# A transformer block on eight cores: products of the identity by itself in five of TensorE's waits

### What does this kernel compute?

```python
ssg = jax.nn.silu(c) @ ada_w + ada_b
msa_shift, msa_scale, msa_gate, mlp_shift, mlp_scale, mlp_gate = jnp.split(ssg, 6, axis=-1)
h = modulate(_layernorm(x, ln1_w, ln1_b), msa_shift, msa_scale)
qkv = h @ qkv_w + qkv_b
scores = jnp.einsum('bhqd,bhkd->bhqk', q, k) / jnp.sqrt(jnp.float32(HD))
attn = jax.nn.softmax(scores, axis=-1)
a = jnp.einsum('bhqk,bhkd->bhqd', attn, v)
a = a.transpose(0, 2, 1, 3).reshape(B, L, D)
a = a @ proj_w + proj_b
x = x + msa_gate[:, None, :] * a
h = modulate(_layernorm(x, ln2_w, ln2_b), mlp_shift, mlp_scale)
h = jax.nn.gelu(h @ fc1_w + fc1_b, approximate=True)
h = h @ fc2_w + fc2_b
x = x + mlp_gate[:, None, :] * h
```

### What was edited?

A new helper multiplies the 128 x 128 identity by itself in fp32, `count` times, into the first 128 columns of a PSUM bank whose content is not needed then. TensorE runs it 30 times before the first transposes, 16 times after the condition's columns, 20 times before the first value projection of the last chunk, 20 times before the wait for the first row of maxima, and 10 times before the first fully connected layer, 96 in all. Nobody reads the products.

```diff
@@ output(u)
                     w = "kqv".index(kind)
                     inner = maxima_in_phase1(u)
+                    if (kind, c, i) == ("v", NCH - 1, 0):
+                        keep_busy(den_ps, 20)
                     first = KT if (1, 0) in inner else 0
@@
+            def keep_busy(dst, count):
+
+
+                for _ in range(count):
+                    nc.tensor.matmul(dst[:, 0:P], ident[:, :], ident[:, :], start=True, stop=True)
+
             pe.wait_ge(ident_done, 1)
+            keep_busy(ring_ps[0], 30)
             transposes(0)
             transposes(1)
             pe.wait_ge(rep_done, KT)
@@
+            keep_busy(mx_ps[0], 16)
             transposes(2)
             transposes(3)
             first_outputs(0, 0)
@@
             for s in range(NG):
+                if s == 0:
+                    keep_busy(den_ps, 20)
                 pe.wait_ge(m_loaded[s], 16)
@@ early_fc1(f)
                     pe.wait_ge(w1_lo_done, 1)
                     pe.wait_ge(norm_done, LAST + TT)
+                    keep_busy(f_bank(0), 10)
                     pe.wait_ge(h2_done, 2)
```

### What did one profiled run look like?

The page is one execution under the profiler, slowest core; times in us unless marked ns, Lnnn a source line. Parts: engine busy times, 40 slices in busy tenths (PEclk is TensorE's granted clock), DMA queues, the critical chain, the costliest instruction groups (busy, mean ns, idle before and its releaser), DMA issues.

```text
span 512.6 us, 6575 instructions; the slowest of 8 cores (503.6 to 512.6 us)
## 1 busy us (share of the span) xinstructions
PE 466.6 (91%) x2424; PEld 302.5 (59%) x2424; DVE 320.4 (63%) x534; ACT 227.8 (44%) x424; POOL 170.9 (33%) x143
## 2 busy tenths in 40 slices
PE   0689899999969699999999999999999977999997
PEld 0378687787757455544554445543343676888885
DVE  7459457878837587656776577644940749445333
ACT  1463424424310166555665476567775447232110
POOL 7210000001000067776676676778670100000000
PEclk9869899999998899999999999999999989999999
DMA  7928897945059411225044200008103960000002
GB/s 185 337 96 191 254 281 211 285 156 142 1 155 213 107 29 45 53 62 124 3 98 107 59 6 5 18 1 255 36 0 100 252 243 1 1 1 0 0 2 82
DMA packets 29016, 53.79 MB, mean 105 GB/s; under 512 B 2920, under 2 KB 2984, under 8 KB 28984
## 3 DMA queue, kind: packets, MB, share of 16 engines
q1 hardware_dynamic: 28984, 53.37, 37.9%
HBM read 41.72 MB, written 11.56 MB: 104 GB/s over the span
## 4 chain that ended last, share of the span: by engine, by line
PE 72%; DVE 12%; DMA 6%; ACT 3%; POOL 3%; issue 3%; SPq 0%; POOLq 0%; ACTq 0%; DVEq 0%
PE bank L597 13%; PE bank L555 11%; PE bank L672 10%; PE bank L663 10%; PE bank L814 9%; PE bank L800 7%; PE bank L682 5%; DVE mpart L1052 3%; POOL pair L341 3%; DMA k_dram<-st 2%; DMA qs<-mrow 2%; DMA ks<-k_dram 2%; PE bank L528 1%; ACT prob L932 1%; PE bank L629 1%
## 5 line engine op out<-in xcount | busy, mean ns | idle before, releaser
L1052 DVE TENSOR_REDUCE mpart<-bank 128x1 f32<-128x512 f32 x256 | 160.7, 682 | 72.7 <-PE bank L555 71.9
L341 POOL TENSOR_TENSOR pair<-prob 128x512 f32<-128x512 f32 x112 | 147.0, 1341 | 111.1 <-ACT prob L932 110.9
L932 ACT ACTIVATE prob<-bank 128x512 f32<-128x512 f32 x256 | 132.6, 616 | 83.9 <-PE bank L663 83.1
L555 PE MATMUL bank<-ks,qs 96*128 96x512 f32 x256 | 108.7, 433 | 9.9 <-DMA qs<-mrow 4.4
L663 PE MATMUL bank<-qs,ks 97*128 97x512 f32 x256 | 93.2, 413 | 1.0 <-ACT prob L932 0.6
L555 PEld LDWEIGHTS bank<-ks,qs 96*128 96x128 f32 x256 | 49.1, 193 | 55.0 <-issue 20.0
L672 PE MATMUL bank<-prob,vs 128*32 128x512 f32 x512 | 63.0, 598 | 0.7 <-ACT prob L932 0.5
L663 PEld LDWEIGHTS bank<-qs,ks 97*128 97x128 f32 x256 | 48.5, 192 | 23.0 <-ACT prob L932 12.1
L502 POOL TENSOR_TENSOR rstd<-var_eps,minus_half 128x1 f32<-128x1 f32 x20 | 11.5, 573 | 121.3 <-DVE var_eps L1011 121.3
L913 ACT ACTIVATE st<-bank,cols 128x512 fp32r<-128x512 f32 x20 | 13.8, 689 | 43.9 <-PE bank L597 36.9
L800 PE MATMUL bank<-h_hi,w_hi 128*128 128x512 f32 (+1 forms) x80 | 28.7, 359 | 4.0 <-DVE h_lo L1232 3.6
(11 more groups left out here) (131 smaller groups left out, 682.6 us busy)
## 6 DMA issues: line engine op xcount, KB each, us to landing
ks<-k_dram SPq DMA_DIRECT2D x48, 256.0 KB, 7.7
k_dram<-st SPq DMA_DIRECT2D x16, 512.0 KB, 7.0
w_raw<-in_fc_w SPq DMA_DIRECT2D x8, 1024.0 KB, 13.1
ada<-in_ada_w SPq DMA_DIRECT2D x6, 1024.0 KB, 11.9
x_in<-in_x SPq DMA_DIRECT2D x8, 512.0 KB, 8.8
qs<-q_dram SPq DMA_DIRECT2D x12, 256.0 KB, 7.6
q_dram<-st SPq DMA_DIRECT2D x4, 512.0 KB, 7.9
wk_raw<-in_qkv_w SPq DMA_DIRECT2D x2, 512.0 KB, 14.0
```

The lines of the kernel that those rows point to most:

```text
L341: engine.tensor_tensor(pair[pair_slot(s, p)][:, j, :], prob[2 * p % RING][:, j, :], prob[(2 * p + 1) % RING][:, j, :], ALU.add).then_inc(p ...
L555: nc.tensor.matmul(mx_ps[n % NBANK][:, :], qs[s % 3][0:STACK, j, q * P:(q + 1) * P], ks[s % 2][0:STACK, j, c * CH:(c + 1) * CH], start=Tru ...
L932: nc.scalar.activation(prob[kt % RING][:, j, :], score_bank(HG * n + j)[:, :], ACT.Exp, scale=SCALE).then_inc(exp_done, 1)
L1052: nc.vector.tensor_reduce(mpart[:, jq, c:c + 1], mx_ps[n % NBANK][:, :], AX_X, ALU.max).then_inc(mx_free, 1)
```

### What were the times without the change?

| | before |
|---|---|
| time, median of 3 runs | 516.33 us (515.85 to 519.38) |
| the profiled execution's own time | 514.38 us |
| span of its slowest core | 512.6 us |
| spans of the 8 cores | 503.6 to 512.6 us |
| mean granted clock of the 8 cores | 0.963 to 0.973 |
| PE busy | 466.6 us (91%) |
| PEld busy | 302.5 us (59%) |
| DVE busy | 320.4 us (63%) |
| ACT busy | 227.8 us (44%) |
| POOL busy | 170.9 us (33%) |
| chain that ended last | PE 72%, DVE 12%, DMA 6%, ACT 3%, POOL 3%, issue 3% |

### What was expected?

TensorE's chain was taken to be bound by waits for data and the low clock behind each. Gains of 4.9 us, less about 0.8 absorbed, gave 4.1 us and 512.2 us, range 508.8 to 516.6.

### Faster or slower?

New time over old: 0.9922, so faster.

The changed kernel takes 513.73 us (median of 9 runs, 510.55 to 514.93) where the kernel before took 517.04 us in the same sessions (9 runs, 515.85 to 519.38): ratio 0.9922, 95% interval 0.9901 to 0.9943. The two medians are 3.3 us apart; the ratio, 0.78% of 517.04, makes it 4.0 us (2.9 to 5.1).

The account below looks back on a forecast made before the run.

Parts of the forecast that it names:

- The first layer: At the first fully connected layer, 24 products on the chain take 4.60 us, two thirds slow: about 1.3 us won.
- The start: Before the first projections, the 30 products bring nothing as the clock is full; 1.4 us of 2.8 is won.
- The loss on the way: Of the 4.9 us summed over the kernel, about 0.8 us is absorbed by transfers and VectorE.
- The price of a product: In all five groups, each added product is two instructions of 0.13 us, up to 0.26 us on TensorE.
- The 20 before the values: Before the last value projections, 1.7 us is lost to the clock, less an overrun of 0.7: 1.0 us won.
- The 20 before the scores: At the scores, 1.9 us and a little before, less 0.5 for overrun and 0.4 for VectorE's maxima: 1.2 us won.
- The strongest way to the other side: At the start, 30 products at low clock take 16 us, delaying work 5 us; gains shrink to 2 us: 519.5 us.

### Why the forecast came out right, and which of its steps did not hold

The forecast was 4.1 us less, 512.2 us. Measured were 513.73 us: 3.3 us less by the medians, 4.0 us by the ratio, 0.9922 (0.9901 to 0.9943). When the same kernel ran again on another chip the ratio was 0.9959 (0.9934 to 0.9983), 2.1 us less, and that interval does not reach the forecast's 4.1. So the direction and the mechanism held on both chips, and the size only on the first.

**The main cause.** TensorE's granted clock fell to its lower level (1.2 of 2.4 GHz) behind waits of the chain, and products in three of them (before the last chunk's values, before the scores, before the first fully connected layer) keep it at 2.4 GHz; at the start they end its first low stretch sooner. The largest single share is that of the 10 products before the first fully connected layer: alone they gave a ratio of 0.9972 (0.9953 to 0.9990) and shortened the mean span of the eight cores by 2.0 us, and the stretch from that layer's first product to the fourth turn of tiles fell from 4.74 us in the mean of the cores to 2.97, with nothing taken back behind it (16.39 us before and 16.38 with them). Ten products of one column, which fill TensorE's time equally (2.29 against 2.40 us) but stream almost nothing, left the stretch at 4.48 us and the clock at 0.57 in the stretch of 4 us in which the first layer's products begin, where it was 1.00 with 128 columns. That separates the clock from the mere presence of instructions on TensorE.

**The first layer: right, and sized too small.** It was put at 1.3 us, from 24 products of 4.60 us, two thirds of them slow. That premise itself gives 1.5: 16 of them came every 0.21 us instead of every 0.12. The trace gives 1.8 us in the mean of the cores and 1.5 us on the core that was read: how many of the 24 products ran slowly differs between cores (4.44 to 5.24 us for the stretch), and the forecast took one core. That the fourth turn hangs on them and carries the gain on held exactly.

**The start: the right sum from the wrong products.** The forecast said that the clock is full before TensorE's first work, so that the 30 products bring nothing, and gave the 1.4 us there to the 16 behind them. Both halves are wrong. TensorE starts at the lower level: the identity products come 11 in 2 us at first and 20 in 2 us from 8 us on, while the recorded clock stands at 1.00 throughout. The condition's products took 3.64 us before and 1.92 after. The 30 bring 1.3 to 1.4 us to the start of the key projections (28.97 to 27.53 us in the mean of the cores): they quicken the condition's products, and everything on VectorE from there to the first projection's low part moves forward by 2.1 to 2.3 us on the cores read. The 16 do not do what they were credited with: the turn at 24 us still takes 1.12 us, and from 28 to 32 us the clock is 0.63. With them the first 48 key products took 7.5 us instead of 7.8 in the mean of the cores, so at most about 0.3 us is theirs there, where 1.4 was expected. The 30 and the 16 never ran apart; this division is read from traces. Without the other products the two groups gave a ratio of 0.9982 (0.9962 to 1.0001), and the mean span of the cores was 1.5 us shorter.

**The loss on the way: not settled.** The forecast allowed 0.8 us for losses in transfers and on VectorE. In the profiled executions of one chip, of the 1.3 us at the start of the key projections about 0.7 arrived at their end. The scatter of this stretch between executions, up to 2.2 us, keeps this a coarse number, and the mean span of the cores, 1.5 us shorter with the 30 and 16 alone, shows no such loss.

**The price of a product: a good bound.** It was put at up to 0.26 us; 20 of them took 4.63 us, 0.23 each at the full clock.

**The 20 before the values: less of an overrun than feared, and a gain that depends on the core.** It was put at 1.0 us. From the last key projection to the turn of the maxima every core now takes 17.8 us. Before they took 15.1 to 19.4, as the key stack came early or late: up to 1.6 us won on the slowest, 2.7 lost on the fastest, which before had then waited 11.8 us for its first score, and 0.4 won in the mean of that execution. Over four profiled kernels without these products the mean is 18.7 us (17.8 to 19.5), over the four with them 17.9. Part of it does not arrive: the row of maxima, sent behind the turn, was under way for 5.9 to 7.0 us in the mean of the cores in the four kernels without these 20, and for 7.4 to 8.1 us in the four with them. The forecast had said that nothing shortens this transfer; that it could become longer it left out. Why it did was not tested.

**The 20 before the scores: by the traces this step failed, by the times it is open.** It was put at 1.2 us. The clock does stay up, and from the first score to the first product with values 5.7 us replace 7.2. But the products end 8.9 us behind the turn of the maxima. In the changed kernel's execution the row had landed by then on 6 of 8 cores, and on a seventh at the same moment, so the scores begin at 9.28 instead of 8.14 us behind the turn. The two stretches together become 0.3 us shorter and not 1.2. The change without these 20 took 15.55 us for them, the whole change beside it 15.72. The forecast set 0.5 us against a delay that is 1.1 us, since it read one core, on which the transfer took 8.13 us; the cores before have 6.5 to 9.4 us between turn and first score, and one 11.8. In the second execution of the whole change the row landed behind the products on four cores, so there a part of the delay is the later row and not the products. The times do not follow the traces: without these 20 the ratio was 0.9979 (0.9960 to 0.9999) and with them 0.9959 (0.9934 to 0.9983), a gap of 1.0 us in their favour which the intervals do not secure, and in the mean span of the cores it is 0.5 us, uncertain by 0.7. With both groups of 20 alone the kernel had 0.9996 (0.9975 to 1.0017), and a mean span 0.7 us shorter.

In the traces, then, the terms come to 1.4 us at the start, 0.4 before the values, 0.3 at the scores and 1.8 at the first layer, 3.9 us where the forecast had 4.9, and 3.1 us are left at the end, so that the 0.8 us allowed for losses fits. The sum came near because its misses partly cancelled, 0.5 us too little at the first layer against 0.6 and 0.9 too much at the two groups of 20; that the start has its 1.4 us is luck, as other products earn it. That the first chip's ratio came within 0.1 us of the forecast is luck too: the traces and the second chip have the change smaller.

The strongest way to the other side, 30 products at the low clock that take 16 us, for 519.5 us (its own terms, 5 us lost and 2 won, give 519.3), began to come true, since the first two dozen instructions did come at the slow pace. But then the pace rose, all 60 instructions took 9.6 us, and they ended at 11.1 us, before the first tile was ready at 12.1.

### What carries over to other kernels?

Fill a wait of TensorE only where a run of its products stands on the chain behind it, and look there at whether the clock really falls. Then look at the wait on every core before sizing the filling, and not only on the profiled one: 20 products of 4.6 us stood against waits of 2.3 to 6.4 us, and where they outlast the wait what follows is late. Look as well at what the filling is made of: 20 instructions of one column each took as long here as 20 of 128 and did not hold the clock. The first products of a kernel deserve a look too: 30 throw-away products ahead of them took the condition's products from 3.64 to 1.92 us, though the recorded clock was 1.00 in both. And where the slowest core changes from run to run, the mean span of all cores shows small effects that the time of the slowest leaves open.

### What did the runs show of the hardware that was not expected?

- The record of the granted clock did not show the start. Here it stood at 1.00 until its first change, between 18 and 27 us on the cores of both kernels, while 128-column identity instructions came every 0.18 us (11 in 2 us) and then every 0.10 us (20 in 2 us), and while the condition's 16 instructions took 3.64 us without and 1.92 us with earlier work. The pace of equal instructions is the better witness. The Trainium skill's table in TensorE: Matmul & The Clock Gate, Part 1, has 1.2 GHz as the default of an idle engine; the paces here agree.
- Twenty instructions of one column with 128 x 128 weights did not hold the clock. Busy for 2.29 us of a 3.7 us wait, they were followed by products every 0.21 us, where 20 of 128 columns were followed by products every 0.12 us.
- The first transfer of the row of maxima, 8 KB, took 8.3 us to land on core 2 of the changed kernel, while the median of its four such transfers was 1.8 us. In the mean of the cores it took 6.7 us before, and 7.4 and 8.1 us in the two executions of the whole change. Other traffic at that time may be the reason (the last loads of key stacks are issued just ahead); this was not tested.
